# A ring of twenty loaded slots instead of sixteen, with the turned gate products moved to the dense gate buffer

## The diff under test

- `UN` is 20: twenty places in the ring, so slot j is loaded once the output of slot j-20 has landed. The blocks of `fw` grow to 20 x (144 + 128) = 5440 of 5632 columns.
- `raT` moves to the second half of `sS`. Its row of ones is set by DVE in step 1, after `add_z(7)`, and ACT waits for it in step 1, before its first copy to `raT`, and no longer before step -1.
- The first 17 loads (`FULL`) go out after the first half of the scatters. Loads 17, 18 and 19 wait for the second half and for the sixth piece of the weights.
- The loop on SP covers slots 20 to 59. The fetches of blocks 0 to 3 follow loads 67, 69, 71 and 73. Blocks 4 and 5 follow after explicit waits for the outputs of slots 59 to 62.
- Tables that have UN entries (`fin`, two column ranges of the constants) grow with it.

```diff
--- before.py
+++ after.py
@@ -41,7 +41,8 @@
 SCH = [(0, 128), (128, 128), (256, 96)]
 NB = len(SCH)
 NS = (2 * N + NE * (P - 1)) // P
-UN = 16
+UN = 20
+FULL = 17
 HELD = 4
 EHELD = 8
 NP = (NS + 1) // 2
@@ -63,9 +64,9 @@
 TAIL_DVE = (6, 7, 8)
 ADD_AT = tuple(range(64, 84))
 COVER = tuple((2 * t * P + NE * (P - 1)) // P for t in DONE)
-FETCH = {63: (0,), 65: (1,), 67: (2,), 69: (3,), 78: (4, 5)}
+FETCH = {67: (0,), 69: (1,), 71: (2,), 73: (3,)}
 FINAL = {6: 3, 7: 4, 8: 5}
-LOOPED = 64
+LOOPED = 60
 NW = 11
 KEPT = 5
 WP = P - 1
@@ -215,9 +216,9 @@
         prod_w = prod[:].rearrange("p b w -> p (b w)")
         sg = prod_w[:, 2 * P:2 * P + 4 * F].rearrange("p (b w) -> p b w", b=4)
         ra = sS[:, 0].rearrange("p c w -> p (c w)")[:, 0:4 * F].rearrange("p (b w) -> p b w", b=4)
-        Wk = fw[:, UN * ROW:UN * ROW + (UN + 8) * P]
-        yb = Wk[:, 0:UN * P].rearrange("p (u e) -> p u e", e=P)
-        raT = Wk[0:FH + 1, UN * P:(UN + 8) * P].rearrange("p (b w) -> p b w", b=2)
+        yb = fw[:, UN * ROW:UN * (ROW + P)].rearrange("p (u e) -> p u e", e=P)
+        turned = sS[:, 1].rearrange("p c w -> p (c w)")[:, 0:8 * P]
+        raT = turned[0:FH + 1].rearrange("p (b w) -> p b w", b=2)
 
         PS = ctx.enter_context(nc.psum_tensor("PS", [P, 8, 512], F32))
         MX, MX2, R1, R2, SUM, CW1, CW2 = range(7)
@@ -358,13 +359,13 @@
             sp.wait_ge(s_wl, KEPT)
             sp.wait_ge(s_em, 1)
             scattered(0)
-            for u in range(UN):
+            for u in range(FULL):
                 load(u, u, None)
             sp.wait_ge(s_fin, 1)
             last = {}
             for n, i in enumerate(FINAL):
                 last[i] = {}
-                for j in range(NS - UN, COVER[FINAL[i] - 1]):
+                for j in range(COVER[1], COVER[FINAL[i] - 1]):
                     k = n * UN + j - (NS - UN)
                     last[i][j] = sp.value_load(fin[0:1, k:k + 1], min_val=16 * (j // UN), max_val=16 * (j // UN + 1))
             scattered(1)
@@ -373,19 +374,25 @@
                 c, w = TAIL[i]
                 sp.dma_start(landing(c, w), y_v[:, c * CL:(c + w) * CL, :, :]).then_inc(d_yl[i], 16)
 
+            sp.wait_ge(s_wh, KEPT + 1)
+            sp.wait_ge(s_wl, KEPT + 1)
+            for u in range(FULL, UN):
+                load(u, u, None)
             with sp.Fori(1, LOOPED // UN) as it:
                 for u in range(UN):
                     load(it * UN + u, u, it)
-            for i in FETCH[LOOPED - 1]:
-                fetch(i)
             for j in range(LOOPED, NS):
                 load(j, j % UN, j // UN)
                 for i in FETCH.get(j, ()):
                     fetch(i)
+            for j in range(NS - UN, COVER[1]):
+                sp.wait_ge(d_y[j % UN], 16 * (j // UN + 1))
+            fetch(4)
+            fetch(5)
 
             def landed(i):
 
-                for j in range(NS - UN, COVER[FINAL[i] - 1]):
+                for j in range(COVER[1], COVER[FINAL[i] - 1]):
                     sp.wait_ge(d_y[j % UN], last[i][j])
 
             def store_added(i):
@@ -783,7 +790,6 @@
             gated_up(7, 2)
             split(10)
             dve.wait_ge(s_wl, NW)
-            dve.memset(Wk[64:96, UN * P:(UN + 8) * P], 1.0).then_inc(k_r1, 1)
 
             def run(p):
                 if has(p + 1):
@@ -821,6 +827,7 @@
                     dense_six()
                 if p == 1:
                     add_z(7)
+                    dve.memset(turned[64:96], 1.0).then_inc(k_r1, 1)
                 run(p)
                 if 2 <= p < 2 + C:
                     attend_part(2 * p - 4)
@@ -972,9 +979,10 @@
                 if has(p - 1):
                     b, w = (p - 1) % 2, width(p - 1)
                     act.wait_ge(r_at, p)
+                    if p == 1:
+                        act.wait_ge(k_r1, 1)
                     act.activation(raT[0:FH, b, 0:2 * w * P], PS[0:FH, AT_BANK[b], 0:2 * w * P], ACT.Copy).then_inc(r_att, 1)
 
-            act.wait_ge(k_r1, 1)
             steps(run)
             c, w = TAIL[TAIL_PE]
             act.wait_ge(r_f, 1)
```

## The computation

```python
x = L0_attn_x
xn = _layernorm(x, axis=-1)
x = x + _L0_attn_ref(xn, ...) + _L0_ffn_ref(xn, ...)

# attention: per token and head a diagonal score, softmax over axis 0
diag_scores = jnp.einsum('cthd,cthd->cth', q, k) / jnp.sqrt(E)
attn = jax.nn.softmax(diag_scores, axis=0)[..., None] * v.sum(axis=1)[:, None, :, :]

# ffn: 16 experts with 176 hidden units, the best two per token, and a shared dense part
top_vals, top_idx = jax.lax.top_k(softmax(xf @ gate_w + gate_b), 2)
a = jax.nn.silu(xf @ w1[e] + b1[e]) * (xf @ w3[e] + b3[e])
y = sum over the two experts of weight * (a @ w2[e] + b2[e])
z = jax.nn.silu(xf @ sw1 + sb1) * (xf @ sw3 + sb3) @ sw2 + sb2
```

## Baseline

| what | us |
|---|---|
| median of 3 runs | 222.52 |
| lowest and highest run | 221.23, 223.85 |
| the profiled execution's own time | 221.3 |
| its span in the trace | 219.7 |
| PE, POOL, DVE, ACT busy | 199.7, 156.8, 155.6, 103.8 |
| 64 scatters to `xslot` (L474), busy | 64.7 |
| 79 scatters to `ydram` (L483), busy | 76.1 |
| PE waits for slot loads, in total | 6.4 |

### Its profile

One profiled execution on the slowest core, in us unless ns is written; L12 is line 12 of the kernel. 1 busy time (PEld: TensorE's weight loads), 2 busy tenths in 40 slices (PEclk: granted clock), 3 DMA queues, 4 the chain that ended last, 5 costly groups with the idle time before them and its releaser, 6 DMA issues.

```text
span 219.7 us, 4644 instructions
## 1 busy us (share of the span) xinstructions
PE 199.7 (91%) x1289; PEld 163.6 (74%) x1289; DVE 155.6 (71%) x398; ACT 103.8 (47%) x220; POOL 156.8 (71%) x173
## 2 busy tenths in 40 slices
PE   7999989999699999899993999999999996999860
PEld 6665577844488665389983999999999994899820
DVE  5989897989999954764872587886555553578780
ACT  2249897425024643524550455565555552555410
POOL 8217667777777777777777777777777777577771
PEclk9999999999999999999999799999999999999996
DMA  5999999961445655311123434343343468739487
GB/s 174 344 352 383 293 210 210 214 193 54 122 149 136 237 139 140 102 58 54 57 66 89 109 109 116 106 126 109 100 130 103 115 185 249 240 98 316 150 274 227
DMA packets 28394, 36.46 MB, mean 166 GB/s; under 512 B 5122, under 2 KB 23810, under 8 KB 28018
## 3 DMA queue, kind: packets, MB, share of 16 engines
q1 hardware_dynamic: 22724, 22.87, 35.6%
q0 software_dynamic: 5104, 12.79, 19.7%
q10 hardware_dynamic: 544, 0.52, 0.7%
HBM read 21.81 MB, written 14.35 MB: 165 GB/s over the span
## 4 chain that ended last, share of the span: by engine, by line
POOL 48%; issue 29%; PE 10%; DMA 8%; SPq 2%; ACT 0%; POOLq 0%; DVE 0%
POOL xslot L474 26%; POOL ydram L483 21%; DMA kc<-in_kc 3%; PE PS L1053 2%; PE PS L1054 2%; DMA ydram<-fw 2%; DMA fw<-xslot 2%; PE PS L1013 2%; PE PS L1001 1%; DMA xslot<-XR,idx 1%; SPq L294 1%; PE PS L1006 1%; PE PS L1189 0%; PE PS L1216 0%; POOL XR L466 0%
## 5 line engine op out<-in xcount | busy, mean ns | idle before, releaser
L483 POOL DMA_INDIRECT ydram<-fw x79 | 76.1, 964 | 25.9 <-issue 23.6
L474 POOL DMA_INDIRECT xslot<-XR,idx x64 | 64.7, 1011 | 20.1 <-issue 17.7
L1216 PE MATMUL PS<-fw 89*128 (+1 forms) x316 | 42.9, 278 | 1.4 <-DVE fw L801 0.7
L1216 PEld LDWEIGHTS PS<-fw 89*128 89x128 f32 (+1 forms) x316 | 39.3, 194 | 1.9 <-issue 1.8
L797 DVE TENSOR_TENSOR sS<-prod,PS 128x352 f32<-128x352 f32 (+1 forms) x40 | 20.6, 516 | 14.2 <-ACT prod L971 11.9
L966 ACT ACTIVATE rxh<-PS 128x256 fp32r<-128x256 f32 (+1 forms) x40 | 15.2, 381 | 32.5 <-PE PS L1176 30.4
L971 ACT ACTIVATE prod<-PS 128x352 f32<-128x352 f32 (+1 forms) x40 | 18.4, 459 | 23.8 <-PE PS L1189 23.8
L1189 PE MATMUL PS<-w13h,rxh 128*128 x79 | 29.1, 368 | 0.0
L801 DVE TENSOR_TENSOR fw<-PS,fw 128x256 f32<-128x256 f32 (+1 forms) x40 | 16.8, 421 | 14.8 <-PE PS L1216 14.8
L882 ACT ACTIVATE sS<-PS,kc 128x512 f32<-128x512 f32 (+1 forms) x18 | 12.1, 684 | 29.9 <-PE PS L1045 21.4
L1189 PE MATMUL PS<-w13l,rxh 128*128 x79 | 25.6, 325 | 0.0
(11 more groups left out here) (146 smaller groups left out, 303.3 us busy)
## 6 DMA issues: line engine op xcount, KB each, us to landing
fw<-xslot SPq DMA_DIRECT2D x79, 72.0 KB, 1.9
fw<-wdram SPq DMA_DIRECT2D x1, 2816.0 KB, 11.0
fw<-in_w POOLq DMA_DIRECT2D x1, 2816.0 KB, 19.7
X<-in_x SPq DMA_DIRECT2D x8, 256.0 KB, 6.2
XR<-ydram SPq DMA_DIRECT2D x4, 512.0 KB, 5.1
fw<-in_w SPq DMA_DIRECT2D x1, 1536.0 KB, 17.1
xnT<-ydram SPq DMA_DIRECT2D x3, 512.0 KB, 4.9
out<-X SPq DMA_DIRECT2D x5, 256.0 KB, 3.5
```

Of the source, the lines that this page charges most:

```text
L474: pool.indirect_dma_start(xslot, bass.IndirectOffsetOnAxis(ap=idx[:, k, t:t + 1], axis=0), XR[:, t, :], None).then_inc(d_sc[k][h][q], 16)
L483: pool.indirect_dma_start(ydram, bass.IndirectOffsetOnAxis(ap=RX[:, v, TOK:TOK + 1].bitcast(I32), axis=0), yb[:, v, :], None).then_inc(d_y ...
L1216: ins = pe.matmul(PS[:, DN_BANK, i * P:(i + 1) * P], raT[0:n, b, (2 * i + k) * P:(2 * i + k + 1) * P], w2[0:n, bass.ds(e * 2 * P + k * P, ...
```

## Timing with the edit

New time over old: 0.988, so faster.

| what | before | changed |
|---|---|---|
| median of 17 runs, us | 221.68 | 219.07 |
| lowest and highest | 220.5, 224.6 | 217.47, 219.98 |
| ratio | | 0.988 (0.9856 to 0.9905) |
| profiled execution: span | 219.7 | 217.2 |

The change makes the kernel 1.2% faster, 2.6 us between the medians. 2.7 us were forecast. The median of before was 222.52 in the three runs that the forecast started from and 221.68 in these seventeen, so the forecast 219.8 lies 0.7 above the measured 219.07.

A forecast was written before the change was run, and what follows sets the result against it. The prediction took POOL's fixed pace to bound the expert stage: 2.2 us from its stream and 0.5 us behind its last scatter made 2.7 us, so the median would go from 222.52 to 219.8 us, range 217.8 to 222.3.

The forecast's parts named there:

- The bound: Expert stage: POOL's output scatters at a fixed distance of 1.264 us, not PE, were said to set the end.
- the rival that PE is the bound: Expert stage: the end follows PE's 5.1 us, giving 217.4 us; chance 0.08.
- POOL's wait near 190: POOL's 2.08 us wait for DVE before slot 60 was to vanish, gaining 2.2 us, or 1.8.
- the 0.45 us near the end: Loss in POOL's last 18 scatter distances before the change; if it recurs, the stream gains 1.8 us instead of 2.2.
- the forecast 3.3 us: PE's lead over POOL behind the late loads: 4.1 us less 0.8 us from DVE's end to POOL's start.
- Pair 8: PE's wait for slot loads there: slot 17 turned at about 117.0 instead of 119.19, PE gaining 2.2 us, upper bound 3.8.
- POOL's backlog of 8.2 us: Start of the expert stage: POOL takes DVE's first outputs 8.2 us late, so PE's losses there cost nothing at first.
- The row of ones: Its 0.91 us setting on DVE moves before the low part of pair 2: between -0.91 and +0.91 us for PE, put at 0.
- Behind POOL's last scatter: The 5.3 us at the kernel's end, 4.3 of it landing, were to shrink by 0.5 us, bounds 0 to 2.1.
- The wait didn't move: Rival: late loads meet the fetches again or PE's lead doesn't last; gain 0 to 1 us, 221.5 to 222.5; chance 0.25.
- case D: Rival: row additions stall DVE in the expert stage because block 4 is fetched late; 224.8 us or more; chance 0.07.

The follow-up runs named there:

- the run with the first wait kept: Ring of twenty as in the change, but loads 16 to 19 each wait for an output, as with sixteen places: 219.06 us, ratio 0.9871 to before.
- the first run with the early stores: Changed kernel with SP storing finished output blocks 0 to 3 between the fetches of blocks 5 to 8: 218.04 us, ratio 0.9823; run again 218.70, 0.988.
- the copies on DVE: Changed kernel with the four copies of the second choice made by DVE instead of POOL: 221.19 us, ratio 0.9951; with stores between fetches too 220.29, 0.9935.
- the run without fetches: Kernel before, ring of sixteen, without the fetches of blocks 0 to 3: 220.68 us, ratio 0.9934.

## Afterwards

### Why the prediction was right

The mechanism was right, but the sum came out in part by luck. It took 2.2 us from POOL's stream and 0.5 from the end, 2.7 in all. The profiles have 1.7 and 1.5, less 0.7 at the start of the stream that the forecast didn't have.

**The bound.** POOL's pace and not PE's was named as what sets the end of the expert stage. The pause on POOL (3.7 us in, 3.6 us out) shows it directly, and the rival that PE is the bound (217.4) is out: PE turned pair 39 4.9 us earlier and the time fell by 2.6.

The page's chain of work that ended last would mislead here. Its part 4 by engine, before and after:

```profile
POOL 48%; issue 29%; PE 10%; DMA 8%; SPq 2%; ACT 0%; POOLq 0%; DVE 0%
```

```profile
PE 49%; POOL 19%; issue 15%; DVE 6%; DMA 5%; ACT 3%; SPq 1%; POOLq 0%; DVEq 0%
```

The change seems to have made PE the bound. But the chain goes over to PE at rows like this one of POOL, which names DVE although POOL was idle no longer than between any two scatters:

```profile
202.68 0.96 POOL L490 DMA_INDIRECT ydram<-fw  x1 [0.31 <-DVE fw L807]
```

From there the chain follows PE back to 187.6 us, through step 35, where 3.8 us of extra work cost nothing.

The Trainium skill's rule that the engine with the highest occupancy is to be optimized first ("Perfetto Trace Analysis", Identifying the Most-Contended Engine) doesn't hold for this stage: PE, with 91% of the span, could be given 3.8 us more work in step 35 at no cost, and POOL, with 72%, took no pause for free. The section makes an exception for TensorE, whose headroom it wants judged by its FLOPs and by the busy share of its weight loads; the latter is 75% here (PEld), above POOL's 72% too. The advice of its section Optimization Strategy, to look for the gaps of an engine within the stretch of interest and for what they wait for, leads to the right place when it is applied to POOL: the 2.08 us of the earlier trace rows.

**POOL's wait near 190.** Forecast gone, and it is gone. The sum took 2.2 us for it, or 1.8 if the 0.45 us near the end recurred. They did: 78 distances took 99.12 us where 78 x 1.264 is 98.6, and two scatters near the end take 1.36 and 1.19 us. So the stream is 1.7 us shorter, just under the lower bound, and the last scatter starts at 213.41, 1.2 us behind the forecast 212.2, of which 0.7 is the later start. When the changed kernel was run again its stream took 99.7 us. The steps on the way came out closely: second input of pair 35 at 187.26 (187.24 forecast), pair 39 at 197.52 (197.3), last output ready at 205.60 (205.5). That closeness is luck in part: in the second profile of the changed kernel PE waits 1.62 us at pair 34 (185.67) and not at 35, pair 39 is turned at 198.58, and the last output is ready at 207.33. POOL waits for DVE in neither. The experiments with eighteen places and with extra PE work show that what counts is PE's lead behind the fetches, and that the forecast 3.3 us of it are real: 3.8 us of extra work in step 35 make POOL idle 0.44 instead of 0.30. (PE met no late load in that profile and turned pair 35 at 186.80, so it had 0.4 us more lead there than forecast.)

**Pair 8.** The lower bound was taken, 2.2 us, with slot 17 turned at 117.0. It was turned at 117.92, because the wait for the second half ended at 115.3 and not at 114.6, but the clock stayed at 1.00, so pair 9 came 2.8 us earlier, between the bounds, and 3.5 earlier relative to POOL's first output scatter. It had no effect on the time, as forecast; the run with the first wait kept agrees.

**POOL's backlog of 8.2 us** was read from one profile, and it is the largest of all. Counted from the end of DVE's first output to POOL's first output scatter it was 7.8 us in the changed kernel, 6.6 when that was run again, 4.1 with eighteen places and 1.5 in the first run with the early stores (the section on the hardware says why). The sum didn't rest on its size: where PE comes late it also finds slot 16 loaded and doesn't wait at pair 8, and near 190 it is the ring that sets the lead. But as a cover for costs at the start of the stage it was overrated.

**The row of ones.** Taken at 0, within 0.9. DVE's timeline and PE's show the cost where it was expected: the setting at 101.71 precedes the low part of pair 2, and PE waits 0.79 us for that before it turns pair 3.

```profile
101.71 0.91 DVE L830 MEMSET sS<- 32x1024 f32 x1 [0.27 <-issue]
```

```profile
103.13 0.44 PE L1184 MATMUL PS<-kc,fw 128*128 128x128 f32 x2 [0.79 <-DVE rxl L798]
```

Before, the same wait stood at the turning of pair 1, behind the setting's old place, and was 0.49 us:

```profile
96.46 0.44 PE L1176 MATMUL PS<-kc,fw 128*128 128x128 f32 x2 [0.49 <-DVE rxl L792]
```

So it costs PE some 0.3 us more at its new place. The run with this part alone gives 0.9992: it is hidden.

**The end was mis-sized.** "Behind POOL's last scatter" was taken at 0.5 us of gain in 0 to 2.1. It measured 1.5. The reason taken for the low value, that blocks 6 to 8 still follow POOL's outputs, is true only of their fetches: DVE's last additions end at 211.02 with 1.55 us of waiting in them, instead of 214.40, so the last two stores of SP start to go out 2.9 us earlier. SP's timeline before and after:

```profile
213.63 1.14 SPq L408 DMA_DIRECT2D out<-X  x2
```

```profile
210.76 2.55 SPq L415 DMA_DIRECT2D out<-X  x2
```

The DMA engines are full (busy share 1.0 or more) from 211 to 217 us before and from 209 to 215 now, so what they have to move is done about 2 us earlier. That this is what shortens the end is argued and not shown: the landings at 213 to 216 us are shorter by 0.3 us only, and no run here moves these stores alone. How large this term is varies from profile to profile: 3.7 to 3.8 us in the change and with the pause on POOL, 2.8 to 3.4 with early stores, 4.3, 4.5, 4.6 and 4.8 with the first wait kept, with extra PE work, with the copies on DVE and with eighteen places, 4.8 to 6.2 in kernels of sixteen places. With one profile of each, only the direction is shown; the run without fetches, 1.2 us slower than the change though POOL doesn't wait for DVE in it, supports that.

**An unforeseen term hid it in the profile.** POOL's first output scatter was 0.7 us later. It is hardly the change's: the first scatter to `xslot` was already 0.9 us later (29.54 against 28.65), and so it was in two kernels of sixteen places (29.56 with the turned products moved, 29.52 without fetches). In the other profiles without a pause the first output scatter lies between 112.8 and 114.7 without order. In the two stretches that the ring acts on, this pair of profiles has 3.2 us, between the spans 2.5. The 2.6 us between the medians of seventeen runs each are the better measure of the change; a term read from one profile of each is good to some tenths of a us at best.

**Rivals.** The wait didn't move (the late load is met by PE's lead), and row additions didn't stall DVE inside the loop. A wait of DVE for a late block does appear, 1.55 us for block 8 after the loop, but it stands behind the last output and not ahead of one. The 224.8 of case D doesn't come out of its own terms: 12 us, with each us beyond 8 costing one, would be 4 above before, 226.5. Nothing else hangs on it.

### What to carry to other kernels

When two engines run at the same pace (2.52 and 2.53 us a pair here), the depth of the buffer between them is worth what the one behind loses when it runs dry (here 1.7 of the 2.5 us between the spans). Work out the lead at the moment of the worst disturbance, add the places that cover it, and stop: two more places did here what four do. An engine at a fixed distance between instructions can be the bound at 72% busy, as POOL is here, and adding 3 to 4 us of idle work to each engine in turn is a cheap way to find out which one the time follows. A term that is worked out from a single row (0.49 us for a copy) should be checked against the distance of its neighbours, which said 0.19.

### What the runs showed of the hardware

POOL's scatters take 0.96 us, but some take 1.1 to 1.6. In the changed kernel each of those looked at overlaps a DVE instruction that reads two operands from SBUF. The timeline of both engines near 95 us:

```profile
94.55 1.56 POOL L481 DMA_INDIRECT xslot<-XR,idx  x1 [0.30 <-issue]
94.58 0.68 DVE L708 TENSOR_TENSOR w13l<-fw,w13h 127x512 fp32r<-127x512 f32 x1
```

The scatter takes 0.60 us more than usual, and the DVE instruction that starts 0.03 us into it takes 0.68. At 58.90 a scatter takes 1.44 with one that starts 0.65 us into it, and at 206.47 one takes 1.36 with two such additions beside it. The Trainium skill says in "SBUF — State Buffer", Who interferes with whom, that a DVE instruction with two SBUF inputs contends with a GpSimd instruction that reads SBUF, and that the order of issue decides which of two waits; of such a two-input instruction it infers that it does not hold up the building of a DMA's descriptors. The rows agree with the contention only in part. All eleven DVE instructions of L708 take the same 0.68 us and all overlap a scatter, but six of these scatters are longer (1.10 to 1.56) and five take 0.95 or 0.96. In the kernel before it is the same six and five. The one at 94.55 starts ahead of the DVE instruction and is itself the longer one. And in the expert stage DVE's row additions, which have two such operands too, run beside scatters of 0.96 us. So the overlap alone doesn't decide, and no run here tests what does. Between POOL's first scatter to `xslot` and its first output 2.4 to 4.7 us are lost against 64 distances of 1.264 us, as much as this change brought or more. In the changed kernel it is 3.9 us: these scatters are busy for 64.5 us where 64 x 0.96 is 61.4, and the copies cost 0.75.

TensorE's granted clock fell to 0.57 behind idle of 2.90 and 0.98 us before the change, and stayed at 1.00 behind 1.69 us after it. It also dips in the first half in every profile but that of before, most often in the third, seventh and twelfth slice, but not in the same ones each time, which was not expected. Nothing here shows why. The page's part 2 (forty slices, tenths of full speed) of the first kernel with early stores:

```profile
PEclk9969995899988999999999999999999999999968
```

The profile of before has no dip there; its only one in the first 39 slices is that behind pair 8. The profiles with dips have PE later and POOL where it was. DVE's timelines of that kernel and of its second run show their first outputs, 110.89 and 107.14 us, where before had 104.98:

```profile
110.89 0.42 DVE L810 TENSOR_TENSOR fw<-PS,fw 128x256 f32<-128x256 f32 x1 [0.40 <-PE PS L1227]
```

```profile
107.14 0.42 DVE L810 TENSOR_TENSOR fw<-PS,fw 128x256 f32<-128x256 f32 x1 [0.49 <-PE PS L1227]
```

A profile of one execution thus gives POOL's place at the start of the expert stage to within 2 us (112.84 to 114.70), and PE's only to within 6: the first outputs of DVE start between 104.98 and 110.95 us in all profiles but that of sixteen places with extra work, where it is 112.69.
